# ScalarE's table load and copies of x moved ahead of its step rows, more products on ones, masks and second key spread later on SyncE

**Trace summary.** How to read it: one execution, slowest core, us unless ns; L and a number is a source line. 1 busy time by engine, 2 the same in 40 slices (tenths; PEclk the granted TensorE clock), 3 DMA queues, 4 the chain that set the end, 5 groups by cost and what they waited for, 6 DMA issues and landing times.

```text
span 137.8 us, 2881 instructions; the slowest of 8 cores (134.4 to 137.8 us)
## 1 busy us (share of the span) xinstructions
PE 124.0 (90%) x996; PEld 109.5 (79%) x996; DVE 82.1 (60%) x327; ACT 65.0 (47%) x189; POOL 40.6 (29%) x64
## 2 busy tenths in 40 slices
PE   7949999999999997996999999999999898998821
PEld 7839878899877895886999999999998687886400
DVE  5832598499999577841016154500248598769983
ACT  0593749879996781200610110010019767799200
POOL 8699701986020901042103200310000212000330
PEclk9986999999999999999999999999999999999996
DMA  4895589889652589802780000000000000000002
GB/s 113 164 316 180 191 178 212 121 262 354 210 150 67 76 247 367 314 13 56 214 320 5 0 5 0 0 0 0 5 0 0 0 0 0 7 2 5 0 0 76
DMA packets 7610, 14.58 MB, mean 106 GB/s; under 512 B 1868, under 2 KB 4172, under 8 KB 7596
## 3 DMA queue, kind: packets, MB, share of 16 engines
q1 hardware_dynamic: 5420, 6.99, 18.7%
q0 software_dynamic: 1840, 6.95, 16.9%
q10 hardware_dynamic: 336, 0.45, 1.3%
HBM read 11.24 MB, written 2.87 MB: 102 GB/s over the span
## 4 chain that ended last, share of the span: by engine, by line
PE 47%; DMA 20%; DVE 9%; ACT 8%; SPq 7%; issue 6%; POOL 1%; DVEq 0%; ACTq 0%
PE PS L890 29%; DMA w_scr<-rel 9%; PE PS L963 7%; DMA w_scr<-w 6%; PE PS L1078 5%; SPq L433 4%; ACT rel L615 3%; DMA band<-w_scr 3%; DMA const_mem<-in_consts 2%; DVE k L706 2%; ACT k L571 2%; PE PS L993 2%; SPq L446 1%; PE PS L919 1%; PE PS L1013 1%
## 5 line engine op out<-in xcount | busy, mean ns | idle before, releaser
L615 ACT ACTIVATE rel<-sm,mx 128x256 f32<-128x256 f32 (+1 forms) x48 | 24.9, 550 | 5.9 <-DVE mx L737 5.1
L737 DVE CUSTOM_DVE_ANT_0 sm<-PS,rel 128x256 f32<-128x256 f32 x32 | 18.2, 621 | 2.6 <-issue 1.9
L460 POOL TENSOR_TENSOR rs<-rs,minus_half 128x1 f32<-128x1 f32 x10 | 5.9, 586 | 45.2 <-DVE rs L668 45.1
L890 PE MATMUL PS<-w,w_mem 128*128 128x128 f32 x128 | 15.8, 278 | 0.0
L646 ACT ACTIVATE w<-PS 128x512 f32<-128x512 f32 x4 | 2.4, 597 | 28.4 <-PE PS L890 28.4
L963 PE MATMUL PS<-k,q 128*128 128x256 f32 x64 | 15.6, 381 | 0.2 <-DVE q L709 0.2
L890 PE MATMUL PS<-rel,w_mem 128*128 128x128 f32 x128 | 15.6, 278 | 0.0
L890 PEld LDWEIGHTS PS<-rel,w_mem 128*128 128x128 f32 x128 | 14.9, 192 | 0.3
L890 PEld LDWEIGHTS PS<-w,w_mem 128*128 128x128 f32 x128 | 14.9, 192 | 0.2
L993 PE MATMUL PS<-const_mem,rel 128*128 128x128 f32 x80 | 12.0, 280 | 1.5 <-ACT wt L565 1.2
L963 PEld LDWEIGHTS PS<-k,q 128*128 128x128 f32 x64 | 11.5, 190 | 1.8 <-DVE q L709 0.6
(11 more groups left out here) (164 smaller groups left out, 224.7 us busy)
## 6 DMA issues: line engine op xcount, KB each, us to landing
w_mem<-in_w POOLq DMA_DIRECT2D x8, 512.0 KB, 8.3
wf_mem<-in_wf POOLq DMA_DIRECT2D x1, 1024.0 KB, 7.1
band<-w_scr SPq DMA_DIRECT2D x4, 192.0 KB, 3.0
late_mem<-in_late POOLq DMA_DIRECT2D x1, 768.0 KB, 8.0
rel<-e_scr SPq DMA_DIRECT2D x4, 158.0 KB, 4.8
w_scr<-w SPq DMA_DIRECT2D x8, 79.0 KB, 4.2
w_scr<-rel SPq DMA_DIRECT2D x8, 79.0 KB, 4.8
e_scr<-v SPq DMA_DIRECT2D x2, 256.0 KB, 7.8
```

Of the source, the lines that this page charges most:

```text
L460: Gp.tensor_tensor(rs[:, n:n + 1], rs[:, n:n + 1], minus_half[:, :], ALU.pow).then_inc(rs_ready, 1)
L615: ins = A.activation(dst, sm[:, n % S_RING, i, 0:nk], ACT.Exp, bias=mx[:, a, h:h + 1], scale=-1.0, accum_out=sums[:, a, h:h + 1])
L737: ins = V.tensor_tensor_reduce(out=sm[:, n % S_RING, i, 0:nk], in0=bank(n % S_RING)[:, i * S:i * S + nk], in1=added, scale=1.0, scalar=3.0 ...
L890: ins = TE.matmul(dst, lhsT, rhs, start=i == 0, stop=i == len(pairs) - 1, **kw)
```

**Timings so far.**

| | before |
|---|---|
| time, median of 3 (lowest to highest) | 139.91 us (139.33 to 140.34) |
| time of the profiled execution | 139.76 us |
| its span, slowest core (all cores) | 137.8 us (134.4 to 137.8) |
| PE busy | 124.0 us, 90% |
| DVE busy | 82.1 us, 60% |
| ACT busy | 65.0 us, 47% |
| granted TensorE clock, mean of a core | 0.969 to 0.986 |

**Computes.**

```python
x = x + xattn_L0(layernorm(x), ctx, ctx)          # 16 heads of 16, relative key and value tables (+-16)
x = x + ffn_L0(layernorm(x))                      # router, 4 experts of 256 -> 1024, gelu, 1024 -> 256, layer norm
x = x + xattn_L1(layernorm(x), ctx, ctx, mask)    # 16 heads, causal and masked
x = x + bitlinear_L1(layernorm(x))                # ternary weight, 8-bit activations
# x, ctx: 8 x 256 x 256 f32; mask: 8 x 256 x 256 bool
```

**Change tried.** ScalarE makes a first copy of one column before it waits for the constants, which brings its table load there. Two of the four step rows of the first half stand ahead of the copies of XT and two behind; one of the second half comes ahead of the band copies of each tile. TensorE gets 14 products on ones instead of 12 at the start, and 3 new ones between the transposes of x and the q products. SyncE loads the masks behind the band read of the first sums step (before: ahead of all sums steps), and spreads the second keys behind the band read of the last sums step of the first layer (before: at the step keys1, ahead of all sums steps).

```diff
-WARM_UP = 12
+WARM_UP = 14
+WAIT_FOR_QUERIES = 3
...
+        first_use = sb("first_use", [P, 1])
...
-            for u in range(T):
-                sp.dma_start(mask_u8[:, u, :], tile(mask, u)).then_inc(mask_loaded, 16)
             for step, u in ORDER:
                 if step == "sums" and u < 2 * T:
...
                     sp.dma_start(band[:, t, half, :, :].rearrange("p j h -> p (j h)"), skewed(w_scr[t], half=half, halves=1)).then_inc(band_loaded[u], 16)
-                elif step == "keys1":
-                    sp.wait_ge(k1_ready, 1)
-                    sp.wait_ge(k1_zeroed, 1)
-                    for r in range(RG):
-                        own = slice(ROWS * r, ROWS * (r + 1))
-                        sp.dma_start(k1[own, r, :, :], k1_plain[own, :, :]).then_inc(k1_spread, 16)
+                    if u == 0:
+                        for m in range(T):
+                            sp.dma_start(mask_u8[:, m, :], tile(mask, m)).then_inc(mask_loaded, 16)
+                    if u == 2 * T - 1:
+                        sp.wait_ge(k1_ready, 1)
+                        sp.wait_ge(k1_zeroed, 1)
+                        for r in range(RG):
+                            own = slice(ROWS * r, ROWS * (r + 1))
+                            sp.dma_start(k1[own, r, :, :], k1_plain[own, :, :]).then_inc(k1_spread, 16)
...
+            act.wait_ge(ones_made, 1)
+            copy(first_use[:, :], ones[:, :])
             act.wait_ge(const_loaded, 16)
             act.wait_ge(steps_spread, 1)
-            spread_steps(0, range(RG))
+            spread_steps(0, range(2))
             for u in range(T):
                 act.wait_ge(xT_psum, u + 1)
                 copy(XT[:, :, of_tile(u)], chunks(bank(XT_BANK[u])[:, 0:C * P])).then_inc(xT_sbuf, 1)
-            spread_steps(1, range(2))
+            spread_steps(0, range(2, RG))
             act.wait_ge(pack_loaded["q"], 16)
...
+            spread_steps(1, range(1))
             for t in range(T):
+                if t == 1:
+                    spread_steps(1, range(1, 2))
                 for o in range(C):
...
                 ins.then_inc(xT_psum, 1)
+            keep_warm(PO, WAIT_FOR_QUERIES)
 
             pe.wait_ge(pack_loaded["q"], 16)
```

**Forecast.** The ScalarE-TensorE chain bounds the head, SyncE's serial chain the second band: 1.9 us gained, less 1.08 for masks, plus 0.8 for keys, less some contention, leaves 1.3 us at the end: 138.6 us, range 137.2 to 139.8.

**After the run.** The edit saved 1.5% of the run time.

| | before | after |
|---|---|---|
| time, median of 20 (lowest to highest) | 140.03 us (138.95 to 143.63) | 139.44 us (136.85 to 142.07) |
| ratio after to before, 95% interval | | 0.985 (0.982 to 0.989) |
| time of the profiled execution | 139.76 us | 141.02 us |
| its spans, eight cores | 134.4 to 137.8 us | 133.7 to 139.1 us |

By the ratio the change makes the kernel 1.5% faster, about 2.0 us. The ratio compares only the executions near the fastest of each side, 7 of the 20 after the change, while the medians hold all of them and lie only 0.6 us (0.4%) apart. So the gain is 2.0 us when things go well, and less over all executions. The profiled execution after has two late cores, 0 and 4, which is why its longest span is no shorter than before; it is read here core by core.

The account below looks back on a forecast made before the run.

Parts of the forecast that it names:

- the head: Start of the kernel, where one chain through ScalarE and TensorE sets the pace; it was to gain about 1.9 us.
- the serial chain of writes and reads: SyncE's chain before the second band: earlier by 1.9 less 1.08 plus 0.8, less some contention: 1.3 us, reaching the end.
- The clock: In the head, q products run at full clock instead of 0.53: 3.65 less 1.9 is 1.75 us gained.
- When the q products start: In the head, TensorE is filled to about 9.25 us, so they start only 0.1 to 0.2 us sooner.
- The products on ones: On TensorE in the head, 0.45 us each: two push the transposes to about 7.1 us, three fill to about 9.25.
- The table load: On ScalarE in the head, 1.28 us at 5.12; loaded early, it no longer delays the copies of x.
- Masks and second keys on SyncE: Masks add 1.08 us of issue between sums 0 and 1; moving 256 KB of keys wins back an estimated 0.8 us.
- Where the head's gain is cut: At the second band, 64.67 us: TensorE's 1.9 us are cut to the 1.3 us by which SyncE's chain moves earlier.
- A wait that costs the clock: TensorE's wait at the second band, 1.09 us in the old trace; no clock loss after it was counted.

Follow-up runs that it names:

- the head's part alone: ScalarE's and TensorE's changes of the head, with masks and second keys where they were, against the kernel before: ratio 0.988 (0.981 to 0.995).

**Why the prediction was right, and where a step of it missed.**

The main cause of the gain is ScalarE's new order in the head. Its table load and four step rows used to stand between TensorE's transposes of x and the copies that the q products need. TensorE stood still for 1.5 to 1.9 us, and on six of eight cores its granted clock then fell to 0.5, 1.2 GHz, in the middle of the q and band products. With ScalarE's part of the head alone the first scores start at 17.5 us on every core, as with the whole change, where before they started at 18.15 to 20.15 us, 19.37 on the mean of the cores: 1.88 us. The measured ratio of 0.985 (0.982 to 0.989) amounts to 2.0 us. In the profiled execution part of the gain is lost again in new waits of TensorE for the bands, the softmax weights that SyncE writes to DRAM and reads back: 0.75 to 2.10 us at the first band on five cores. That such waits also make the other slower executions slow is likely, but they were not profiled.

- **Direction and size.** Forecast 138.6 us with 137.2 to 139.8 around it, 1.3 us less than before. Measured a median of 139.44 us, 0.6 us less than before, and a ratio worth 2.0 us. Direction and range held, and the forecast lies between the two measures. That it fits so well is in part luck: the head gave more on the core that was followed than the 1.9 us said, and the serial chain of writes and reads less than the 1.3 us said.
- **The clock.** That the q products would run at full clock, 1.95 instead of 3.65 us, was right. Adding only the products on ones kept the clock on all eight cores and brought the first scores from 19.37 to 18.22 us on the mean, so the clock is 1.15 of the 1.88 us. The Trainium skill ("TensorE: Matmul & The Clock Gate", What's actually happening) has it that the clock is gated by how busy TensorE has been; the trace agrees, in that TensorE kept the clock once products on ones filled 0.83 us of the idle stretch.
- **When the q products start: mis-sized.** The prediction priced the new products on ones at 0.45 us each, from those at the very start, and so had TensorE filled to 9.25 us and the q products hardly sooner than 9.39. Behind the transposes three of them took 0.83 us, 0.28 each, the two at the start hardly moved the end of the transposes (7.48 us before, 7.48 to 7.66 after), and the q products started at 8.02. Not all of that start was worth something, which the prediction did not see either: the keys' products could not start before GpSimd's padded weight at 11.84 us. On the core that was followed the scores came 2.65 us sooner; 1.70 us of it is the clock, so of the 1.37 us of earlier start 0.95 us reached the scores.
- **The products on ones.** The prediction took them for what keeps the clock. With ScalarE's part alone the q products start at 7.43 us on most cores, straight behind the transposes, and the head's clock stays at 1.00 without any of the five new ones. The first scores come at 17.5 us with and without them.
- **The table load.** It took 1.28 us before and after; moved from 5.12 to 1.16 us it lies in the wait for the first inputs. The Trainium skill ("ScalarE: Activation LUTs", What ACT_TABLE_LOAD costs) gives about 1283 ns for the load; the trace agrees with 1283 ns. The page adds about 1380 ns of drain to a switch of tables; here the next instruction of ScalarE started as the load ended, at 6.42 us before the change and at 2.46 us after, and the measurement decides.
- **Masks and second keys on SyncE.** The prediction set 1.08 us lost by the masks against 0.8 us won by the second keys. Their two moves do cancel: SyncE's part alone gave a ratio of 1.002 (0.997 to 1.008). With the head's gain in, the second keys' move helps and the masks' move hurts: with the masks alone back in their old place the ratio was 0.976 (0.971 to 0.980), 1% better than the whole change, though the two were measured on different occasions. With the head's part alone it was 0.988 (0.981 to 0.995), and the first band read went out 1.6 us later than with the keys spread late; the prediction had put 0.8 us on that. The masks take 0.91 us of issue between two writes of the serial chain. The write behind them then took up to 5.7 us to its read, but the masks' transfer did not do that: with the weight loads late, where the masks stand in the same place, it took 3.1 to 3.5 us. Each slow one in the whole change had a 16 KB packet of kind "instruction" in it, which no line of the kernel issues, and packets of the write that were still left went out only as that one ended.
- **Where the head's gain is cut: the wrong place.** The prediction said that most of TensorE's gain travels to the second band, at 64 us, and is cut there, because SyncE's chain moves earlier by only 1.3 us. The new waits stand at the first band, at 43 to 45 us, where no core waited before: 0.75 to 2.10 us on five cores. TensorE now gets there sooner than the band does, as the chain moved by 0.5 us at its second read (mean of the cores) and 0.7 us at its fourth. The old trace held the warning. After the change the waiting products started 3.0 to 3.15 us behind the issue of the second read; before it, on the slowest core, they started 3.85 us behind it (41.88 to 45.73 us). So there were some 0.8 us of slack at the first band, an estimate from these two, and the head gave 1.9 us. What keeps SyncE is how long its writes take to land beside the experts' weight loads: with four of those loads moved away the same write needed 3.1 us instead of 5.75 to 7.65, and the wait at the first band was gone on every core. The wait came back at the second band, 1.89 to 4.36 us, and the kernel was 1.9% slower than before.
- **A wait that costs the clock: put at nothing.** The prediction counted a wait at a band by its length alone. On the slowest core of the profiled execution TensorE stood 2.46 us at the second band, and its granted clock then fell to 0.50 from 65 to 68 us: sixteen records took 3.49 us there and 2.00 us on a core that kept the clock, 1.5 us on top of the wait.
- **The slowest core.** The prediction followed one core. The head's gain there is 2.65 us, but on the two cores that had kept the clock it is only 0.65 and 0.70 us, and the kernel's time is set by whichever core waits longest at the bands.

What stays open: why the landing of the first write differs so much from core to core of one execution (5.75 to 7.65 us for the same transfers), and what sets the moment of the instruction packet, which fell into the second write on five cores of the whole change and on one with the masks in their old place. Each of these counts is of one execution, so how much of the difference between the two kernels is the 0.91 us of issue and how much is chance in that meeting is not shown.

**What to carry to other kernels.**

Before adding work that keeps TensorE busy, look at what it waits for: here a table load and rows that nobody needed yet stood ahead of two copies on another engine, and reordering them made the added products superfluous. When a gain from the head meets a serial chain of DRAM writes and reads, measure the slack at every point where the chain is awaited, not only at the one where the old trace shows a wait: here 0.8 us of slack stood against a gain of 1.9 us. Keep other issues out from between the steps of the chain. On several cores read the milestone on each of them: the two that had kept their clock reached the scores at 18.15 and 18.19 us, and so showed before anything was run that the clock alone was worth some 1.2 us of the mean of 19.37.

**What the runs showed of the hardware.**

- A standstill of TensorE of 1.5 to 1.9 us in the head cost the clock on six of eight cores of one execution and not on the other two; in another, standstills of 0.86 to 1.31 us cost it on none. Later in the kernel one of 2.10 us at the first band cost nothing, and one of 2.46 us at the second cost 1.5 us more in slower products; with the weight loads late, waits of 1.94 to 4.36 us there brought the clock to 0.50 on seven cores, and one of 1.89 us did not.
- The first products on ones took 0.22 us per record (28 in 6.20 us) although the profile's granted clock reads 1.00 there, and 0.14 us (6 in 0.83 us) a little later. On the other cores of that execution the same 28 took 4.94 to 6.34 us. A rate from the first microseconds of a kernel is no price for the same product later.
- Four writes of 79 KB to DRAM took 3.1 us from first issue to the read behind them without the weight loads, 5.75 to 7.65 us beside 2 MB of them, and 7.6 to 11.7 us beside 4 MB.
- One 16 KB packet of kind "instruction" took 1.0 to 1.7 us on the five cores where it met the second write. On each of them packets of the write started within 0.02 us of its end, and the write took 1.0 to 2.5 us longer to its read than on the three cores that it missed.
